# The setup split into five pieces in the scheduler's own table, with bias columns computed directly

### Which function is being tuned?

```python
u = layernorm(xn) * ln_w + ln_b               # xn: 8 x 1024 tokens of 512
zxbcdt = u @ in_proj_w.T                      # 512 -> 2320 columns: z 1024, xBC 1280, dt 16
z, xBC, dt = split(zxbcdt)
dt = softplus(dt + dt_bias)
xBC = silu(causal_conv4(xBC) + conv_b)        # 10 tiles of 128 channels
y = ssd_scan(xBC, dt, A) + D * xs             # 16 heads of 64, state 128
y = rmsnorm(y * silu(z)) * gamma
out = x + y @ out_proj_w.T                    # 1024 -> 512
```

### What does the change do?

The setup's steps enter the scheduler's table. The weight columns come in five pieces in a new order (last three conv tiles and dt, conv tiles 0 to 3, conv tiles 4 to 6, then the two halves of z). Bias columns for the conv tiles come out of one-column matmuls (`slice_bias`), with no transposes; for z they stay rows. `w_out` is loaded and split after the pieces. `weights_ready` goes; each consumer waits for its own piece. The stage buffers lie elsewhere in SBUF. Two constants set how block 1 is woven into block 0.

```diff
+AHEAD_1, CONV_START_1 = (0.0, 3.7), -0.25
-CUTS = (0, 512, 1024, 1456, 1888, WC + NH)
+PIECES = ((DI + 7 * P, WC + NH), (DI, DI + 4 * P), (DI + 4 * P, DI + 7 * P), (0, 512), (512, DI))
+TILES = ((7, 10), (0, 4), (4, 7))
+PIECE_OF = (1, 1, 1, 1, 2, 2, 2, 0, 0, 0)
...
+    for n in range(len(PIECES)):
+        add("SP", 0.5, ("slice_in", n), [("slice_low", n - 2), ("slice_bias", n - 2)] if n > 1 else [], extra=6.0 if n else 2.0)
+        add("ACT", 2.6 if n else 3.4, ("slice_high", n), [("slice_in", n), last(("slice_high", n - 1)) if n else None])
+        add("DVE", 2.7 if n else 3.2, ("slice_low", n), [("slice_high", n)])
...
+    add("SP", 0.5, ("wout_in",), [("slice_in", len(PIECES) - 1)], extra=11.0)
...
-    first = feed(norms(0), 14.0 + CK * 0.6, True)
-    for n in range(NC5):
-        first.to((n + 1) / NC5)
-        plan.append(("stage", n))
-    first.to(1)
-    plan.append(("bias",))
-    plan.append(("weights_ready",))
     plan.settle()
     record = Record()
-    record.append(("logits", 0))
-    record.append(("cum", 0))
-    for gen in (convolutions(0), iter([("z", 0, 0), ("z", 0, 1)])):
-        Feed(gen, 1, record).to(1)
+    record.steps += [("slice_bias", 0), ("turn", 0, 0), ("turn", 0, 1), ("turn", 0, 2), ("turn", 0, 3),
+                     ("slice_bias", 1), ("logits", 0), *(("conv", 0, ct) for ct in CONVS[:2]), ("slice_bias", 2), ("cum", 0),
+                     *(("conv", 0, ct) for ct in CONVS[2:5]), ("slice_bias", 3), *(("conv", 0, ct) for ct in CONVS[5:8]),
+                     ("slice_bias", 4), *(("conv", 0, ct) for ct in CONVS[8:]), ("z", 0, 0), ("z", 0, 1)]
     ahead = Feed(turns(1), TURNS, record)
...
-            others.append(Part(ahead, 0.5, 2.6) if i else Part(ahead, 0.3, 4.0))
-            others.append(Part(Feed(convolutions(i + 1), NCT * 2.6, record), CONV_START, CONV_END))
+            others.append(Part(ahead, 0.5, 2.6) if i else Part(ahead, *AHEAD_1))
+            others.append(Part(Feed(convolutions(i + 1), NCT * 2.6, record), CONV_START if i else CONV_START_1, CONV_END))
...
+            def slice_bias(n):
+                s = stage[n % 2]
                 q.wait_ge(S.stage[n % 2], 16 * (n // 2 + 1))
+                wait_given_back(q, "slice_bias", n)
+                bk = bank("slice_bias", n)
+                if n < len(TILES):
+                    for m in range(TILES[n][1] - TILES[n][0]):
+                        for k in range(KD):
+                            ins = pe.matmul(bk[:, m:m + 1], s[:, k, m * P:(m + 1) * P], lb[:, k:k + 1], start=k == 0, stop=k == KD - 1)
...
+                else:
+                    for k in range(KD):
+                        ins = pe.matmul(bk[:], lb_bc[:, k, :], s[:, k, :], start=k == 0, stop=k == KD - 1)
                 ins.then_inc(S.wb_mm, 1)
-            def bias():
-                q.wait_ge(S.wb, NC5)
-                for c in range(NCT):
-                    wait_given_back(q, "bias", n=c)
-                    pe.transpose(bank("bias", n=c)[:, 0:P], bias_bc[:, DI + c * P:DI + (c + 1) * P], id32).then_inc(S.rb_mm, 1)
-            def weights_ready():
-                q.wait_ge(S.rb, NCT)
...
             def conv(i, ct):
                 q.wait_ge(S.xT, CK * (i + 1))
+                q.wait_ge(S.wlo_m, PIECE_OF[ct] + 1)
...
-                sp.dma_start(wout_f[:], w_out.rearrange("(k p) n -> p k n", p=P)).then_inc(S.small, 16)
+            def wout_in():
+                sp.dma_start(wout_f[:], w_out.rearrange("(k p) n -> p k n", p=P)).then_inc(S.wout, 16)
```

More of the change, by code:

```diff
@@ L64 @@
 GAPS = (112, 32, 496, 112)
+GAP_PREP = 7232
 class Queue:
@@ L427, in arrange @@
 def arrange(plan, line):
-    first = [(name, 0) for name in ("x_in", "stat0", "stat1", "stat2")]
-    first += [(name, 0, c) for c in range(CK) for name in ("xn", "row_high", "xh", "row_low", "low", "skip", "turn", "turn_out")]
+    first = [("x_in", 0)]
     alone = Order(plan.twin(), first)
@@ L454, in arrange_steps @@
         name, a, b = (*step, 0, 0)[:3]
-        if name == "turn":
+        if name == "slice_bias":
+            add("PE", 4.9 if a > 2 else 3.5, step, [("slice_in", a)], [("single", [("bias_get", a)])])
+        elif name == "turn":
             add("PE", 0.45, step, [("low", a, b)], [("single", [("turn_out", a, b)])])
         elif name == "logits":
-            add("PE", 1.33, step, [("turn_out", a, c) for c in range(CK)], [("single", [("logits_out", a)])])
+            add("PE", 1.33, step, [("turn_out", a, c) for c in range(CK)] + [("slice_low", 0)], [("single", [("logits_out", a)])])
         elif name == "cum":
@@ L461, in arrange_steps @@
         elif name == "conv":
-            add("PE", 2.6, step, [("turn_out", a, CK - 1)], [("single", [("raw", a, b)])])
+            add("PE", 2.6, step, [("turn_out", a, CK - 1), ("slice_low", PIECE_OF[b])], [("single", [("raw", a, b)])])
         elif name == "gram":
@@ L468, in arrange_steps @@
         elif name == "z":
[L469 removed]
+            add("PE", 3.02, step, [("turn_out", a // CK, CK - 1), ("slice_low", 3 + b), ("bias_get", 3 + b)], [("single", [("z_silu", a, b)])])
         elif name == "gate":
@@ L476, in arrange_steps @@
         elif name == "proj":
-            add("PE", 5.18, step, [("gate_out", a)], [("single", [("proj_out", a)])])
+            add("PE", 5.18, step, [("gate_out", a), ("wout_low", KI - 1)], [("single", [("proj_out", a)])])
         elif name == "rank_in":
@@ L485, in arrange_steps @@
             add("PE", 3.55, step, [("mask", a), ("xdt", a)], [("pair", [("y2", a)])])
+    for n in range(len(PIECES)):
+        add("SP", 0.5, ("slice_in", n), [("slice_low", n - 2), ("slice_bias", n - 2)] if n > 1 else [], extra=6.0 if n else 2.0)
+        add("ACT", 2.6 if n else 3.4, ("slice_high", n), [("slice_in", n), last(("slice_high", n - 1)) if n else None])
+        add("DVE", 2.7 if n else 3.2, ("slice_low", n), [("slice_high", n)])
+        if n > 2:
+            add("ACT", 0.7, ("zbias_high", n), [("slice_bias", n)])
+        add("DVE", 0.7, ("bias_get", n), [("zbias_high" if n > 2 else "slice_bias", n), ("bias_get", n - 1) if n else None])
+    add("SP", 0.5, ("wout_in",), [("slice_in", len(PIECES) - 1)], extra=11.0)
+    for k in range(KI):
+        add("ACT", 0.62, ("wout_high", k), [("wout_in",) , ("slice_high", len(PIECES) - 1), last(("wout_high", k - 1))])
+        add("DVE", 0.67, ("wout_low", k), [("wout_high", k), ("wout_low", k - 1) if k else ("slice_low", len(PIECES) - 1)])
     for i in range(NBLK):
@@ L488, in arrange_steps @@
             add("SP", 0.5, ("x_in", i), [("skip_store", i - 1)], extra=12.0)
[L489 to L503, removed]
@@ new lines, in arrange_steps @@
+        seen = [("low", i - 1, CK - 1), ("skip", i - 1, CK - 1)] if i else []
+        add("DVE", 3.2, ("stat0", i), [("x_in", i)] + seen)
+        add("POOL", 1.5, ("pow1", i), [("stat0", i)])
+        add("DVE", 1.2, ("stat1", i), [("pow1", i)])
+        add("POOL", 1.5, ("pow2", i), [("stat1", i)])
+        add("DVE", 0.25, ("stat2", i), [("pow2", i), last(("logits_out", i - 1))])
+        for c in range(CK):
+            before = (i, c - 1) if c else (i - 1, CK - 1)
+            two = (i, c - 2) if c > 1 else (i - 1, CK - 2 + c)
+            add("ACT", 0.81, ("xn", i, c), [("stat2", i)] + [last((name, *before)) for name in ("low", "row_low", "xh")])
+            add("ACT", 0.62, ("row_high", i, c), [("xn", i, c), last(("rows_out", i - 1))])
+            add("ACT", 0.72, ("xh", i, c), [("xn", i, c), last(("turn", *two))])
+            add("POOL", 1.3, ("row_low", i, c), [("row_high", i, c)])
+            add("DVE", 0.9, ("low", i, c), [("xh", i, c)])
+            add("ACT", 0.81, ("skip", i, c), [("xn", i, c)])
+            add("ACT", 0.58, ("turn_out", i, c), [("turn", i, c)] + [last(("z", CK * (i - 2) + CK - 1, 1))])
@@ L504, in arrange_steps @@
         add("SP", 0.5, ("skip_store", i), [("skip", i, c) for c in range(CK)], extra=11.4)
-        add("DVE", 0.8, ("logits_out", i), [("logits", i)] + ([("cum_copy", i - 1), ("raw", i - 1, CONVS[-1])] if i else []))
+        add("DVE", 0.8, ("logits_out", i), [("logits", i), ("bias_get", 0)] + ([("cum_copy", i - 1), ("raw", i - 1, CONVS[-1])] if i else []))
         add("DVE", 0.23, ("dt_arg", i), [("logits_out", i)])
@@ L515, in arrange_steps @@
             raw_before = ("raw", i, CONVS[k - 1]) if k else ("raw", i - 1, CONVS[-1]) if i else None
-            add("ACT", 1.1, ("raw", i, ct), [("conv", i, ct), before, raw_before, ("logits_out", i)])
+            add("ACT", 1.1, ("raw", i, ct), [("conv", i, ct), before, raw_before, ("logits_out", i), ("bias_get", PIECE_OF[ct])])
             add("ACT", 0.81, ("tap0", i, ct), [("raw", i, ct)])
@@ L533, in arrange_steps @@
         add("ACT", 0.25, ("open_b", ch), [("open", ch), state_before(ch)])
-        add("DVE", 1.22, ("xdt", ch), [("open", ch), last(("intra", ch - 1))] + ([] if ends(ch - 1) else [("xw", ch - 1)]))
```

(139 more changed lines are left out.)

16 lines of the change are left out of this document (6 added, 10 removed).

### Where does the old version spend its time?

How to read it: one execution, slowest core, us unless ns; L and a number is a source line. 1 busy time by engine, 2 the same in 40 slices (tenths; PEclk the granted TensorE clock), 3 DMA queues, 4 the chain that set the end, 5 groups by cost and what they waited for, 6 DMA issues and landing times.

```text
span 3833.3 us, 72420 instructions
## 1 busy us (share of the span) xinstructions
PE 3566.6 (93%) x28354; PEld 2164.8 (56%) x28354; DVE 2961.8 (77%) x5342; ACT 2539.4 (66%) x4781; POOL 1847.3 (48%) x1483
## 2 busy tenths in 40 slices
PE   4799999999999999998758999999999999999998
PEld 2455555555555555555435656555666556656655
DVE  3888898988888888988967677776777777777664
ACT  3777777777777777775436656676666756666665
POOL 0233332423233332323437877775665755665565
PEclk7899999999999999999869999999999999999999
DMA  3333332233333223232264343353343433333333
GB/s 112 85 78 69 84 76 67 75 84 81 76 77 78 64 75 89 75 78 53 53 101 98 66 74 76 66 110 79 69 80 72 101 77 74 72 72 79 69 61 43
DMA packets 297668, 294.27 MB, mean 77 GB/s; under 512 B 38663, under 2 KB 222599, under 8 KB 295280
## 3 DMA queue, kind: packets, MB, share of 16 engines
q1 hardware_dynamic: 241008, 186.70, 19.5%
q0 software_dynamic: 56320, 102.94, 15.3%
HBM read 176.19 MB, written 101.71 MB: 72 GB/s over the span
## 4 chain that ended last, share of the span: by engine, by line
PE 71%; DVE 15%; ACT 6%; issue 4%; DMA 3%; POOL 1%; SPq 0%; another core or an unknown queue 0%; DVEq 0%; ACTq 0%; POOLq 0%
PE pair L1234 9%; PE pair L1365 8%; PE pair L1280 7%; PE pair L1317 6%; PE pair L1480 6%; PE pair L1327 5%; PE pair L1380 4%; PE pair L1394 4%; PE pair L1440 2%; PE pair L1441 2%; DVE smx L1880 2%; PE pair L1299 2%; PE pair L1410 2%; PE pair L1308 2%; ACT de L2069 2%
## 5 line engine op out<-in xcount | busy, mean ns | idle before, releaser
L1626 DVE SCALAR_TENSOR_TENSOR cv<-raw,taps,cv 128x512 f32<-128x512 f32 x480 | 429.7, 905 | 63.1 <-ACT cv L2039 59.9
L2323 POOL TENSOR_TENSOR ph<-pf,ph 128x512 f16<-128x512 f32 x256 | 365.2, 1427 | 190.3 <-ACT ph L2183 188.4
L1880 DVE TENSOR_REDUCE smx<-pair 128x2 f32<-128x514 f32 x512 | 349.5, 685 | 102.3 <-PE pair L1410 99.6
L1234 PE MATMUL pair<-xhT,whi 128*128 128x512 f16 x1280 | 381.4, 380 | 0.2
L1913 DVE TENSOR_TENSOR ph<-pf,ph 128x512 f16<-128x512 f32 x256 | 259.7, 1014 | 99.0 <-ACT ph L2183 98.7
L1280 PE MATMUL pair<-zhi,xhT 128*128 128x512 f16 x1024 | 325.4, 379 | 1.2 <-ACT ob L2101 1.2
L1317 PE MATMUL pair<-ohi,yT 128*128 128x512 f16 x1024 | 316.7, 381 | 1.1 <-ACT yT L2096 1.1
L2069 ACT ACTIVATE de<-de,cum 128x128 f32<-128x128 f32 x1024 | 309.8, 389 | 1.0
L2177 ACT ACTIVATE pf<-pair 128x1024 f32<-128x1024 f32 x256 | 262.4, 1025 | 34.9 <-PE pair L1441 27.8
L2328 POOL TENSOR_TENSOR ohl<-of,ohl 128x256 f16<-128x256 f32 x256 | 213.9, 836 | 128.9 <-ACT ohl L2188 127.2
L2317 POOL DMA_INDIRECT y<-res,slot_i x128 | 205.9, 1608 | 140.4 <-ACT res L2202 124.7
(11 more groups left out here) (272 smaller groups left out, 10520.7 us busy)
## 6 DMA issues: line engine op xcount, KB each, us to landing
de<-cum SPq DMA_DIRECT2D x64, 1024.0 KB, 9.3
rows<-rowt SPq DMA_DIRECT2D x16, 1040.0 KB, 5.7
xin<-x SPq DMA_DIRECT2D x16, 1024.0 KB, 7.2
y<-xin SPq DMA_DIRECT2D x16, 1024.0 KB, 4.6
y<-ob POOLq DMA_DIRECT2D x64, 256.0 KB, 4.3
qb<-qa SPq DMA_DIRECT2D x32, 512.0 KB, 4.4
rbc<-rank SPq DMA_DIRECT2D x63, 256.0 KB
wst<-wkv SPq DMA_DIRECT2D x32, 256.0 KB
```

The source lines that it names most:

```text
L1234: ins = pe.matmul(bk[:], w[:, k, ws], xt[:, ha, k, :], start=n == 0, stop=n == 3 * KD - 1)
L1626: ve.scalar_tensor_tensor(c_[:], r_[:, t:t + BLK], taps[:, ct, t:t + 1], c_[:], ALU.mult, ALU.add).then_inc(done, 1)
L1880: ve.tensor_reduce(smx[:, qt, 2 * h2:2 * h2 + 2], sc[:, :, 0:NK + 1], AX.X, ALU.max)
L2323: po.tensor_tensor(p_[:, 1, 1], f[:, 1], p_[:, 0, 1], ALU.subtract).then_inc(S.plp, 1)
```

### What were the times without the change?

| what | value |
|---|---|
| median of 3 runs | 3842.74 us (3838.58 to 3843.24) |
| profiled execution, its time | 3834.9 us |
| profiled execution, its span | 3833.3 us |
| PE / DVE / ACT / POOL busy over the span | 93% / 77% / 66% / 48% |
| logits of block 0 begin on PE | 81.00 us |
| first convolution matmul of block 0 | 91.70 us |
| first chunk opens (L1259) | 145.12 us |

### What did the forecast say?

No engine is full in the first 150 us; TensorE paces from 160 us. Logits 38 us earlier, a 70 us stretch instead of 64 and 3 to 8 us for late rows were netted as 29 to 33 us less: 3811 us, range 3791 to 3829.

### What happened to the run time?

Change in run time: -0.46%.

The changed kernel takes 3820.21 us (median of 7 runs, 3814.18 to 3828.52); the kernel before, run more often beside it, 3838.58 us (7 runs, 3833.20 to 3843.24). The ratio is 0.9954, 95% interval 0.9940 to 0.9968: faster by 0.46%, some 18 us. The profiled execution took 3814.18 us, the shortest of the seven; its span is 3812.8 us against 3833.3 before.

What follows compares the result with a forecast made beforehand.

Steps and rivals of the forecast that it cites:

- The first normalised row near 20 us: Setup of block 0: the first normalised row, at 31.57 us before, was to start near 20 us.
- Logits at 43 us, 38 earlier: Block 0's logits were to start at 43 us instead of 81, 38 us earlier.
- From the logits to the first chunk 70 us instead of 64: Block 0, logits to first chunk: 70 us instead of 64, with three weight pieces and w_out moved in.
- forecast 113: Opening of block 0's first chunk, at 145.12 us before: expected at about 113 us, 32 us earlier.
- Three rows of block 1 move out of this stretch: Between block 0's logits and first chunk: three rows of block 1 were to leave this stretch.
- The late rows hold back block 1's convolutions by 3 to 8 us: After the first chunk's TensorE work: three late rows were to delay block 1's convolutions by some 3 to 8 us.
- Later blocks at TensorE's pace keep what is left: Later blocks, at TensorE's pace, were to hardly move; a rearranged schedule could shift them some us either way.
- The sum: Whole kernel: net about 29 to 33 us less, likeliest 3811 us.
- The rival, TensorE stalling on late pieces and rows: Block 0: first chunk opens near 145, late rows cost three times 3.5 us, ending at 3853 us; slower by over 0.2%: 0.04.

### Why was the prediction right in sign and range, and too high in gain?

The main cause of the outcome: the change holds two halves that pull against each other. One is the new setup. The other is the weave, two constants that place block 1's rows and convolutions later in TensorE's order. The new setup by itself, with the weave of block 1 left as it was, takes 3802.87 us, 0.9913 of the kernel before (0.9893 to 0.9933), a gain of about 33 us. The new weave by itself, in the kernel before, takes 3847.00 us, 1.0031 of it (1.0019 to 1.0043), a loss of 10 to 12 us. Together they gave 3820.21 us, 0.9954. Within the weave it is the late start of the convolutions that costs: with the rows turned early, putting only that start back took the projection of block 0's third chunk (a chunk's last step on TensorE) from 207.34 to 197.12 us and the time from 3815.37 to 3802.87.

- *The first normalised row near 20 us, once w_out's load and split no longer stand ahead of it.* ScalarE began it at 22.55 us, against 31.57 before: some 2.5 us late.
- *Logits at 43 us, 38 earlier.* They began at 46.87, 34.1 earlier. The forecast had no term for the bias columns that now stand between the last row and the logits: TensorE spent 6.72 us on them, from 40.14. With w_out loaded and split first again the logits began at 56.80, so 9.9 us of the gain is w_out; how much of the rest is the barrier and the transposes was not tried apart.
- *From the logits to the first chunk 70 us instead of 64.* It took 64.3. VectorE was busy 55.13 us in it instead of 43.53: most of the added splits went into idle time. With w_out's load and split out of this stretch it took 61.2 us, so they cost 3.1 us of it. The first chunk opened at 111.17 us, forecast 113: close by luck, as logits 4 us late and a stretch 6 us short nearly cancel. With every bias step ahead of the logits it opened at 129.19, so letting logits and convolutions start on the first pieces is worth 18.0 us at this point.
- *Three rows of block 1 move out of this stretch.* Two do. TensorE turned three of the four rows ahead of the first chunk before, and one now; VectorE finished all four there before, and two now (at 101.77 and 108.58 us, 0.7 us each). It gained nothing: with the rows turned early again the first chunk opened at 109.49, not later but 1.7 us earlier.
- *The late rows hold back block 1's convolutions by 3 to 8 us.* This is the step that failed, in size and in how it works. The price was 12.0 us at the third chunk's projection (209.11 against 197.12 with the old weave) and 16 to 17 us in the times. The two profiled spans differ by only 11.0, as the changed kernel's profiled execution was the fastest of its seven, 6 us under the median; what makes its executions scatter is not shown. The convolutions start 24.8 us after the first chunk's opening instead of 8.3, and with the rows turned early but the convolutions late this projection still came at 207.34: 10.2 of the 12.0 us are there without late rows. Late rows with early convolutions were not run.
- Two things go with the late weave. VectorE, which has the taps (the multiply-adds) of every convolution to do, stands idle 21.6 us from the first chunk's opening to the third projection, against 13.0 with the old weave, and then has the backlog in front of the third chunk's own steps, where TensorE waits 5.5 us for a VectorE product. And TensorE's clock falls: waiting 8.2 and 7.6 us ahead of the first chunk, it was granted 0.50, and the chunk's intra step took 7.06 us instead of 3.76. That step took 7.06 us with the new weave alone too, and 3.76 with the rows turned early. Spare matmuls in those waits held the clock at 1.00; they put off the first chunk by 2.9 us and yet brought the third projection 3.8 us forward, and the time to 3811.89 us. The two overlap, since the kernel with early rows and late convolutions also ran part of the first chunk at half clock (0.53 between 130 and 135 us); the runs do not split them cleanly.
- *Later blocks at TensorE's pace keep what is left.* Nearly: the lead over the kernel before was 22.3 us at the third projection and 20.5 at the end.

The sum was wrong as well. Logits 38 us earlier, less 6 us ahead of the first chunk and 3 to 8 behind it, leave 24 to 29 us; the forecast wrote 29 to 33, and its 3811 us lies 31.7 us under the 3842.74 it started from. So its number holds nothing for the late rows. Its own terms give 3814 to 3819 us, which is nearer to the measured 3820.21. The gain was 18.4 us by the medians; the forecast missed the time by only 9 us, and lies with it inside 3791 to 3829, in part because the kernel before measured 4.2 us lower in the later runs.

The rival, TensorE stalling on late pieces and rows, had the first chunk open near 145 us; it opened at 111.17. Its price for the late rows, 10.5 us, was nearer to the measured 12.0 than the forecast's own.

### What carries over to other kernels?

When a change moves steps in the order of one engine, ask which engine lives on their output, and read the granted clock beside the busy time: behind the first chunk TensorE was busy 27.65 of 28.80 us, but at a clock of 0.74, while VectorE, with no convolutions of block 1 to work on, did 17.89. Setup work that fits into idle time of the first block costs little there (3.1 us for w_out, which has 5.39 us of VectorE work), so price a moved setup by the engine's idle time in the stretch that receives it. A change of two halves is to be forecast and tried by halves: here the better kernel, some 16 us faster than the whole change, was one half of it. And add a forecast's terms up again before using the sum.

### What did the runs show of the hardware?

The granted clock of TensorE in stretches of 5 us, changed kernel (columns as in the windows above): it is at 1.00 (2.4 GHz) before TensorE stands idle, at 0.50 (1.2 GHz) in the idle stretch from 105 to 110 us and still through 115 to 125 us, with TensorE busy all of those ten, and at 1.00 again from 130 us.

```profile
90.00:95.00 5.00, 4.40 (x22) 2.06 (x20) 4.89 (x9) 4.91 (x14) 0.00 (x0) 1.00 0.00 0
105.00:110.00 5.00, 0.00 (x0) 0.00 (x0) 5.00 (x8) 5.00 (x12) 2.35 (x1) 0.50 0.01 2
115.00:120.00 5.00, 5.00 (x25) 5.00 (x25) 1.19 (x2) 3.03 (x3) 1.82 (x1) 0.50 0.00 0
120.00:125.00 5.00, 5.00 (x30) 4.11 (x30) 2.38 (x4) 2.49 (x5) 0.21 (x1) 0.50 0.25 72
130.00:135.00 5.00, 5.00 (x76) 3.41 (x74) 2.95 (x8) 1.73 (x3) 0.00 (x0) 1.00 0.62 221
```

The Trainium skill, page "TensorE: Matmul & The Clock Gate", section "What's actually happening", names these two levels as the states of the clock gate; the rows agree.

Some VectorE instructions took longer where GpSimd worked. In the third chunk of the changed kernel these rows of the timeline (start us, us) stand against each other, VectorE first:

```profile
195.41 3.06 DVE L1640 SCALAR_TENSOR_TENSOR cv<-raw,taps,cv 128x512 f32<-128x512 f32 x2
198.39 1.64 DVE L1587 SCALAR_TENSOR_TENSOR xh<-xn,nrm,xh 128x512 f16<-128x512 f32 x1
205.19 0.74 DVE L1640 SCALAR_TENSOR_TENSOR cv<-raw,taps,cv 128x512 f32<-128x512 f32 x1
```

```profile
195.63 2.29 POOL L2259 TENSOR_TENSOR state<-state,decs 128x1024 f32<-128x1024 f32 x1 [7.74 <-issue]
197.88 1.60 POOL L2246 TENSOR_TENSOR rowt<-xn,rowt 128x512 f16<-128x512 f32 x1
```

A tap takes 0.74 us elsewhere; two of them took 3.06 beside GpSimd's 2.29, and a row's low half 1.64 instead of the 0.74 it has at 101.77 us, with GpSimd idle. Each time VectorE ends about half a us after GpSimd's operation. The Trainium skill, page "SBUF — State Buffer", section "Who interferes with whom", says that a VectorE instruction with two SBUF inputs contends with a GpSimd one that reads SBUF; these rows agree. No run here took it away, so what it adds to the 5.5 us wait for VectorE in the third chunk is open.
